# A new order of the same instructions on four engines of a gated cross-attention kernel

## The edit

The calls in the step of each of the four computing engines are put in another order, and so are those of the prologue and the epilogue. The functions that are called, and the instructions in them, stay. On TensorE the parts of group `near[0]` now end within its own step: the last transposes of its scores and the first half's transposed attention move from the next step to the end of this one, and so do the attention's output projection and the transposed residual of `near[-1]`, while queries and values are made one step ahead. A few waits move with their parts, mainly in the setup of the experts' low-rank weights. The rest of the prologues and the epilogues is laid out anew in the same manner and is left out here.

The step of TensorE (the function runs for groups 4 to 29; `near[0]` is the step's own group, `near[-2]` the group two before it):

```diff
@@ -1822,28 +1833,15 @@
             def step(i, first):
                 near = neighbours(i, first)
                 if near[0]:
-                    queries(near[0])
-                if near[-1]:
-                    transpose_scores(near[-1], 1, 2)
-                    transpose_scores(near[-1], 1, 3)
-                    attended_by_token(near[-1], 0)
-                if near[-2]:
-                    attention_transposed(near[-2])
-                if near[0]:
                     scores(near[0], 0)
-                if near[-2]:
-                    attention_output(near[-2])
-                if near[0]:
-                    values(near[0])
-                if near[-2]:
-                    hidden_input(near[-2])
                 if near[-1]:
                     attend(near[-1], 1)
-                if near[0]:
-                    transpose_scores(near[0], 0, 0)
                 if near[-2]:
                     inner(near[-2])
                     hidden_first(near[-2], 0)
+                if near[0]:
+                    transpose_scores(near[0], 0, 0)
+                if near[-2]:
                     hidden_first(near[-2], 1)
                     hidden_second(near[-2], 0)
                 if near[0]:
@@ -1863,15 +1861,31 @@
                     keys(near[1])
                 if near[0]:
                     transpose_scores(near[0], 0, 1)
+                if near[-2]:
+                    hidden_output(near[-2], 2)
+                    hidden_output(near[-2], 3)
+                if near[0]:
                     transpose_scores(near[0], 0, 2)
                     transpose_scores(near[0], 0, 3)
                     transpose_scores(near[0], 1, 0)
-                if near[-2]:
-                    hidden_output(near[-2], 2)
-                    hidden_output(near[-2], 3)
-                if near[0]:
+                if near[1]:
+                    queries(near[1])
+                if near[0]:
+                    transpose_scores(near[0], 1, 1)
                     attend(near[0], 0)
-                    transpose_scores(near[0], 1, 1)
+                if near[-1]:
+                    attention_transposed(near[-1])
+                if near[0]:
+                    transpose_scores(near[0], 1, 2)
+                if near[1]:
+                    values(near[1])
+                if near[-1]:
+                    attention_output(near[-1])
+                if near[0]:
+                    transpose_scores(near[0], 1, 3)
+                    attended_by_token(near[0], 0)
+                if near[-1]:
+                    hidden_input(near[-1])
 
             def bias_table():
```

The step of VectorE:

```diff
@@ -1255,58 +1258,62 @@
                 near = neighbours(i, first)
                 if near[0]:
                     add_bias(near[0], 0, 0)
+                    row_maxima(near[0], 0, 0)
                     add_bias(near[0], 0, 1)
                 if near[-2]:
-                    first_residual(near[-2])
-                if near[0]:
-                    row_maxima(near[0], 0, 0)
+                    inner_low(near[-2])
+                if near[0]:
                     add_bias(near[0], 0, 2)
                     row_maxima(near[0], 0, 1)
+                    add_bias(near[0], 0, 3)
+                    row_maxima(near[0], 0, 2)
                 if near[-2]:
-                    hidden_input_low(near[-2])
-                if near[0]:
-                    add_bias(near[0], 0, 3)
-                    values(near[0])
-                if near[-2]:
-                    inner_low(near[-2])
-                if near[0]:
-                    row_maxima(near[0], 0, 2)
+                    hidden_sum(near[-2], 0)
+                if near[0]:
                     row_maxima(near[0], 0, 3)
                 if near[-2]:
-                    hidden_sum(near[-2], 0)
+                    hidden_sum(near[-2], 1)
                 if near[0]:
                     add_bias(near[0], 1, 0)
+                    add_bias(near[0], 1, 1)
+                    row_maxima(near[0], 1, 0)
+                    add_bias(near[0], 1, 2)
                 if near[-2]:
-                    hidden_sum(near[-2], 1)
-                if near[0]:
-                    add_bias(near[0], 1, 1)
-                    add_bias(near[0], 1, 2)
-                    row_maxima(near[0], 1, 0)
+                    hidden_sum(near[-2], 2)
+                if near[0]:
                     add_bias(near[0], 1, 3)
                 if near[-2]:
-                    hidden_sum(near[-2], 2)
+                    hidden_sum(near[-2], 3)
+                if near[0]:
+                    row_maxima(near[0], 1, 1)
                 if near[-1]:
                     normalise(near[-1], 1)
                 if near[-2]:
-                    hidden_sum(near[-2], 3)
                     second_statistics(near[-2])
-                if near[0]:
-                    row_maxima(near[0], 1, 1)
+                if near[1]:
+                    keys_low(near[1], 0)
+                if near[-2]:
+                    second_residual(near[-2])
+                if near[0]:
                     row_maxima(near[0], 1, 2)
+                if near[1]:
+                    queries_low(near[1])
+                if near[0]:
+                    row_maxima(near[0], 1, 3)
```

The start of TensorE's prologue, and the waits that were moved with it:

```diff
@@ -1893,141 +1907,141 @@
                 queries(whole[0])
                 values(whole[0])
                 scores(whole[0], 0)
+                lora_means()
                 first_expert_means(0)
                 transpose_scores(whole[0], 0, 0)
-                lora_means()
+                first_expert(0)
                 scores(whole[0], 1)
+                keys(whole[1])
+                queries(whole[1])
                 first_expert_means(1)
-                keys(whole[1])
-                first_expert(0)
                 transpose_scores(whole[0], 0, 1)
+                transpose_scores(whole[0], 0, 2)
+                first_expert(1)
+                transpose_scores(whole[0], 0, 3)
                 values(whole[1])
-                first_expert(1)
-                transpose_scores(whole[0], 0, 2)
-                transpose_scores(whole[0], 0, 3)
+                attend(whole[0], 0)
                 transpose_scores(whole[0], 1, 0)
                 transpose_scores(whole[0], 1, 1)
...
@@ -1604,6 +1611,8 @@
 
             def values(group):
                 g, par, half = group
+                if isinstance(g, int):
+                    pe.wait_ge(ctx_lo, g + 1)
                 if isinstance(g, int) and g < 3:
                     if g > 0:
                         pe.wait_ge(v_evac, g)
@@ -1619,6 +1628,8 @@
                 if isinstance(g, int) and g == 0:
                     pe.wait_ge(q_split, 2)
                 if isinstance(g, int) and g == 1:
+                    pe.wait_ge(w0_ready, 2)
+                if isinstance(g, int) and g == 2:
                     pe.wait_ge(w0_ready, 4)
                 if isinstance(g, int) and g < 3:
                     if g > 0:
@@ -1785,7 +1796,7 @@
 
             def lora_means():
                 pe.wait_ge(setup_la, 64)
-                pe.wait_ge(w0_row, 1)
+                pe.wait_ge(bias_row_ready, 1)
                 for c in range(DC):
                     last = nc.tensor.matmul(o_bank[:, 256:256 + 2 * RANK], mean_neg[:, :],
                                             la_raw[:, c, :, :].rearrange("p e r -> p (e r)"),
@@ -1797,9 +1808,9 @@
                 pe.wait_ge(const_ready, 9)
                 pe.wait_ge(setup_wi, 16)
                 if f == 0:
-                    pe.wait_ge(bias_row_ready, 1)
+                    pe.wait_ge(la_ready, 1)
                 if f == 1:
-                    pe.wait_ge(la_ready, 1)
+                    pe.wait_ge(w0_ready, 2)
                 for c in range(DC):
                     last = nc.tensor.matmul(o_bank[0:2 * RANK, :], mean_sel[:, :], wi_raw[:, c, half_f],
                                             start=(c == 0), stop=(c == DC - 1))
@@ -1811,10 +1822,10 @@
                 pe.wait_ge(la_centre, 3)
                 if f == 0:
                     pe.wait_ge(q_lo, 1)
+                    pe.wait_ge(w0_row, 1)
+                if f == 1:
+                    pe.wait_ge(q_lo, 2)
                     pe.wait_ge(w0_row, 2)
-                if f == 1:
-                    pe.wait_ge(w0_ready, 2)
-                    pe.wait_ge(w0_ready, 2)
                 for c, bank_ in ((0, o_bank), (1, y_bank)):
                     nc.tensor.matmul(bank_[:, :], la_row[:, c * P:(c + 1) * P], lb_row[:, half_f],
                                      start=True, stop=True).then_inc(w0_psum, 1)
```

ScalarE's step, and a wait of `context_high`:

```diff
@@ -637,6 +637,8 @@
                 act.wait_ge(ctx_loaded[par], 16 * (half + 1))
                 if from_group(g, 1):
                     act.wait_ge(v_done, g)
+                    if isinstance(g, int):
+                        act.wait_ge(k_done, g)
                 act.activation(CTX[0][:, :, :], CT[:, par, :, :], ACT.Copy).then_inc(ctx_hi, 1)
 
```

(136 more changed lines are left out.)

492 lines of the change are left out of this document (243 added, 249 removed).

## What the kernel has to compute

```python
def xattn(src, dst, mask, Wq, Wk, Wv, Wo, rel_bias):      # H = 16, D_K = 16
    q = (dst @ Wq.T).reshape(B, T_q, H, D_K)
    k = (src @ Wk.T).reshape(B, T_k, H, D_K)
    v = (src @ Wv.T).reshape(B, T_k, H, D_K)
    scores = einsum('bqhd,bkhd->bhqk', q, k) + rel_bias[:, rp_bucket][None]
    scores = where(mask, scores, -1e9)
    out = einsum('bhqk,bkhd->bqhd', softmax(scores), v).reshape(B, T_q, 256)
    return out @ Wo.T

def expert(h, wi, wo, A, Bm):                              # 256 -> 1024 -> 256, rank 16
    inter = relu(h @ wi.T + (h @ A.T) @ Bm.T)
    return inter @ wo.T

x = x + tanh(g_xattn) * xattn(ctx, layernorm(x), mask, Wq, Wk, Wv, Wo, rel_bias)
x = x + tanh(g_ffn) * sum(top_k_values[k] * expert(layernorm(x), wi, wo, A[k], Bm[k]) for k in range(2))
```

## Baseline

| what | before |
| --- | --- |
| median of three runs | 993.94 us |
| the profiled execution's own time | 995.29 us |
| its span in the trace | 993.6 us |
| TensorE matmuls (PE) busy | 958.1 us, 96% |
| VectorE (DVE) busy | 724.6 us, 73% |
| GpSimd (POOL) busy | 567.9 us, 57% |
| ScalarE (ACT) busy | 553.9 us, 56% |
| PE busy from 0 to 25 us | 11.13 us |
| PE busy from 25 to 50 us | 23.45 us |
| PE busy from 50 to 75 us | 21.41 us |
| PE busy from 300 to 500 us | 197.01 us |
| PE busy from 950 to 994 us | 39.01 us |
| mean granted TensorE clock | 0.991 |

### Profiler output for the unedited kernel

How to read it: one execution, slowest core, us unless ns; L and a number is a source line. 1 busy time by engine, 2 the same in 40 slices (tenths; PEclk the granted TensorE clock), 3 DMA queues, 4 the chain that set the end, 5 groups by cost and what they waited for, 6 DMA issues and landing times.

```text
span 993.6 us, 27929 instructions
## 1 busy us (share of the span) xinstructions
PE 958.1 (96%) x10458; PEld 888.1 (89%) x10458; DVE 724.6 (73%) x1444; ACT 553.9 (56%) x1004; POOL 567.9 (57%) x593
## 2 busy tenths in 40 slices
PE   4989999999999999999999999999999999999998
PEld 3579999999999999999999999999999999999998
DVE  3899777777777777777777777777787777788653
ACT  2365655555655555655555655555655555655554
POOL 3566665555665555665555765555765565765434
PEclk8799999999999999999999999999999999999999
DMA  7411111101111101111101111101111101100000
GB/s 215 148 39 50 60 50 58 46 31 56 58 48 55 45 29 56 58 48 55 46 27 58 58 48 48 52 26 58 58 48 47 54 26 58 60 18 23 23 22 22
DMA packets 54704, 51.71 MB, mean 52 GB/s; under 512 B 4978, under 2 KB 54258, under 8 KB 54658
## 3 DMA queue, kind: packets, MB, share of 16 engines
q1 hardware_dynamic: 53794, 51.08, 16.6%
q10 hardware_dynamic: 864, 0.00, 0.0%
HBM read 42.63 MB, written 8.44 MB: 51 GB/s over the span
## 4 chain that ended last, share of the span: by engine, by line
PE 85%; DVE 6%; ACT 4%; issue 2%; DMA 1%; SPq 1%; POOL 0%; ACTq 0%; DVEq 0%; POOLq 0%
PE i L1754 18%; PE y L1780 18%; PE s L1669 9%; PE o L1684 6%; PE y L1580 5%; PE i L1570 4%; PE y L1570 4%; PE i L1580 4%; PE i L1768 3%; PE y L1589 3%; PE y L1725 3%; PE s L1651 2%; DVE O_lo L1092 2%; DVE Q_lo L1092 2%; ACT Q_hi L664 2%
## 5 line engine op out<-in xcount | busy, mean ns | idle before, releaser
L465 POOL TENSOR_TENSOR T<-T,top 128x512 f32<-128x512 f32 x256 | 262.7, 1042 | 311.2 <-DVE top L1076 311.0
L675 ACT ACTIVATE PT<-s 128x512 f32<-128x512 f32 x256 | 146.8, 599 | 121.5 <-PE o L1684 66.4
L472 POOL TENSOR_TENSOR H_lo<-hf,H_hi 128x512 fp32r<-128x512 f32 x128 | 164.3, 1305 | 86.3 <-ACT H_hi L731 86.1
L1067 DVE SCALAR_TENSOR_TENSOR T<-s,rstd,bias 128x512 f32<-128x512 f32 x256 | 185.4, 744 | 2.6 <-PE s L1651 1.5
L1076 DVE TENSOR_REDUCE top<-T 128x4 f32<-128x512 f32 x256 | 167.5, 673 | 1.1
L1754 PE MATMUL i<-XT_lo,wi_hi 128*128 128x256 f32 x500 | 143.2, 286 | 0.2 <-DVE hf L1149 0.2
L1780 PE MATMUL y<-wf_hi,H_lo 128*128 128x256 f32 x496 | 141.6, 285 | 0.0
L1669 PE MATMUL s<-ident,T 128*128 128x128 f32 x1024 | 138.5, 276 | 3.1 <-POOL T L465 3.1
L1754 PE MATMUL i<-XT_hi,wi_lo 128*128 128x256 f32 x500 | 139.7, 279 | 0.0
L1754 PE MATMUL i<-XT_hi,wi_hi 128*128 128x256 f32 x500 | 139.4, 279 | 0.0
L1780 PE MATMUL y<-wf_lo,H_hi 128*128 128x256 f32 x496 | 138.9, 280 | 0.0
(11 more groups left out here) (183 smaller groups left out, 2251.2 us busy)
## 6 DMA issues: line engine op xcount, KB each, us to landing
CT<-ctx_t SPq DMA_DIRECT2D x32, 256.0 KB, 2.9
XL<-x_t SPq DMA_DIRECT2D x32, 256.0 KB, 2.8
XS<-x SPq DMA_DIRECT2D x32, 256.0 KB, 3.0
X<-x SPq DMA_DIRECT2D x32, 256.0 KB, 3.5
out<-X SPq DMA_DIRECT2D x32, 256.0 KB, 2.2
MB<-mask_scratch SPq DMA_DIRECT2D x32, 128.0 KB, 3.0
bias<-bias_scratch SPq DMA_DIRECT2D x4, 256.0 KB, 4.8
wi_raw<-wi_t SPq DMA_DIRECT2D x1, 1024.0 KB, 8.9
```

What stands on the lines that cost most here:

```text
L465: nc.gpsimd.tensor_tensor(T[:, b, j, :, :], T[:, b, j, :, :], top[:, b, j, :].unsqueeze(2).broadcast_to([P, 4, SEQ]), ALU.subtract).then_i ...
L472: nc.gpsimd.tensor_tensor(HS[1][:, 2 * n:2 * n + 2, :], hf[:, n % 2, :].rearrange("p (f t) -> p f t", f=2), HS[0][:, 2 * n:2 * n + 2, :].b ...
L675: act.activation(PT[:, j, :], s_bank[j][:, :], ACT.Exp).then_inc(exp_done, 1)
L1067: nc.vector.scalar_tensor_tensor(out=T[:, b, j, :, :].rearrange("p i k -> p (i k)"), in0=s_bank[j][:, :], scalar=rstd1[:, par, b:b + 1], i ...
```

## Measured

The kernel now needs 1.7% less time.

The changed kernel takes 976.58 us, median of four runs from 975.32 to 978.27 us, against 994.14 us before (four runs): a ratio of 0.9825 with a 95% interval from 0.9806 to 0.9844. The profiled execution took 976.37 us with a span of 974.6 us, 19.0 us shorter than before; the granted TensorE clock was 0.993, against 0.991. The medians are 17.6 us apart and not 19.0, as the profiled execution of the kernel before, with 995.29 us, was slower than its median.

The account below looks back on a forecast made before the run. TensorE was taken to bound the kernel, so only holes could be won: 0.5 us a step over 26 steps gives 13 us, both ends 3 us, 994 - 13 - 3 = 978 us, 80% between 964 and 994 us.

Parts of the forecast that it names:

- TensorE bounds the kernel, and only holes can be won: Whole kernel: TensorE is busy nearly all of the span, the order removes none of its work; one step takes 29.93 us.
- Two stops of 0.35 us each, 0.7 us a step: Bank y chain: transposed attention waits for Q_lo, output projection for O_lo; 0.2 us each by records, 0.35 us in all.
- The new order fills both: Both stops: about 1.4 us needed behind the queries is covered; nearly 2 us stands behind the transposed attention against about 1.2.
- 0.2 us a step lost at the second scores: First to second scores: distance shrinks about 3 us; VectorE needs 5.0 to 5.5 us, TensorE has about 5.4 us other work.
- its thin margins: Residual chain, in the shadow of VectorE's row maxima: margins of 0.2 to 0.5 us.
- 26 steps at 0.5 us, 13 us: Steps: 0.7 us won at the stops less 0.2 us at the second scores, 0.5 us a step, 13 us over 26.
- 3 us from both ends: Prologue and epilogue: 3 us won together; PE idles about 19 us in the first 75 us, much of it on loads.
- The other side, an operation of VectorE late in every step: Second scores and residual chain late by 0.744 us, holes give back only 0.25 us: 1007 us; chance of slower 0.14.

## Afterwards

### Why the prediction was right, and which of its sizes were wrong

**The main cause.** The change took 0.73 us out of each of 26 steps, 19 us in all, because TensorE hardly stands still any more in the chain queries, transposed attention, output projection. These use one PSUM bank in turn, and between them ScalarE and VectorE must each read it. Before, TensorE waited 10.8 us for Q_lo and O_lo by the records, and lost 0.95 us a step with the slow starts; the changed kernel loses 0.24 us there, 0.71 us less. With 0.44 us of TensorE's work taken out of the first gap alone, a step grew by 0.43 us and the kernel to 989.27 us. With the values (1.42 us) taken out of the second gap alone, it grew by 0.98 us and the kernel to 1002.34 us. Neither run touched another engine. The rest of the step changed by about 0.3 us in either direction, which cancels: four transposes of scores directly behind the attention, twice a step at 0.59 instead of 0.44 us, are gone, and the transposes of the residual now wait for VectorE.

**TensorE bounds the kernel, and only holes can be won: right.** It has the same 10458 matmuls and went from 96% to 97% busy; the step's holes paid for the whole gain.

**Two stops of 0.35 us each, 0.7 us a step: right in kind, too small.** They measure 0.95 us a step: holes of 0.70 us, with the start of the transposed attention in them, and 0.25 us for the slow first matmuls of the projection. The records of waits show only 0.4 us of it, as a matmul counts as busy for 0.28 us while the next could start after 0.12 us.

**The new order fills both: right for the second, nearly for the first.** The second gap has 0.44 + 1.42 = 1.86 us of work for 1.40 us of waiting, and O_lo is ready 0.25 to 0.34 us before the projection's first matmul starts. The first has 0.44 + 1.01 = 1.45 us for 1.49 us and is a little short: the transposed attention still starts 0.15 us behind Q_lo in every step, as where its wait is recorded. Of the 0.24 us left there about 0.12 us is this wait, and the rest goes with the attention's narrow matmuls in front. With the values in the first gap and the attention in the second, the first wait was gone, but the projection started 0.05 us behind O_lo in every step, and the kernel took 976.87 us, no less.

**0.2 us a step lost at the second scores: wrong.** The changed kernel has no recorded wait there, and little to spare: the second scores start 0.09 to 0.15 us behind the last of the four bias additions in every step, and 3.3 us behind it before. VectorE's four bias additions and what lies between them were done in the time that TensorE spent on the attention, the inner product and the hidden layer. A new loss of about the same size, 0.28 us a step, stood elsewhere: the transposed residual takes 0.63 instead of 0.44 us in one step of the trace, as it starts 0.06 us behind VectorE's residual in every step. The prediction had named this chain among its thin margins.

**26 steps at 0.5 us, 13 us: too small.** It was 26 x 0.73 = 19 us, since the stops were larger and the second scores cost nothing. The late residual, which costs what had been put on the second scores, is paid by the transposes that no longer stand behind the attention; the prediction had no term for these.

**3 us from both ends: wrong.** Up to the inner product of group 2 the gain is 0.07 us, and from group 28 to the end the changed kernel is 0.13 us slower (87.21 against 87.08 us). The first of these is less certain than it looks, as the changed kernel and five more with the same prologue took between 130.00 and 133.00 us up to this point. In the first 75 us TensorE idles as long as before: 20.1 us against 19.0. It waits for loads of the mask, the query weights and the low-rank weights, which an order on the computing engines doesn't bring sooner. The two errors, 6 us too little and 3 us too much, cancel in part: 978 us were forecast and 976.58 us measured. That it came so close is in part luck.

**The other side, an operation of VectorE late in every step: not what happened, but near.** With VectorE's statistics placed in front of O_lo, and TensorE's order in the step left alone, the kernel took 988.94 us: 0.46 us a step back, of the 0.73 won. The gain needs both, work in TensorE's gap and a VectorE that delivers within it.

**What stays open.** The new orders of ScalarE, VectorE and GpSimd don't shorten the two stops by themselves: with both gaps given nearly their old room on TensorE alone, and the other engines left as changed, the two stops cost 1.09 us a step, against 0.95 us before with 0.14 us more work in the second gap. That kernel took 1002.41 us, as it also had a third stop of 0.43 us a step in front of the queries. The other half wasn't tried: TensorE's new order on the old orders of the others, so how far it would get without them isn't known.

The Trainium skill's page "Perfetto Trace Analysis", section "Optimizing Tensor Performance", says that independent groups of matmuls should rotate through PSUM banks, so that the evacuation of one overlaps the next. The trace agrees: the chain itself stays in bank `y`, as all eight banks are in use, and what hides its evacuations is work for the banks `s`, `i` and `o`, here 1.86 us of it over 1.40 us.

### What to carry to other kernels

When an engine is busy 96% of the time and each step has a serial chain through one buffer, compare for every link the other engines' time with the bound engine's own independent work in that gap. Fill each gap past that time with something to spare: 1.45 us of work left a short wait behind 1.49 us and behind 1.40 us, and 1.86 us left none. Look at every link of the chain when moving a part, since work put in one gap is missing in another: four transposes of 0.44 us moved from in front of the queries to behind them opened a stop of 0.43 us a step there. A stop costs more than its recorded wait, and a short one has no record at all, so measure it from start to start.

### What the runs showed of the hardware

- A stop of TensorE costs a slow start on top: twelve matmuls of 256 columns took 1.67 or 1.68 us behind a recorded wait for one of their inputs and 1.42 us without one, in all kernels here. A recorded wait of 0.2 us a step in the run with VectorE's statistics first cost 0.46 us. Counted from its first start to that of the transposes behind it, the projection took 1.51 us there and 1.41 us in the changed kernel, so about 0.1 us of the 0.25 us is slower issue; the rest, by estimate, is overlap that is lost, as a record of 0.28 us is normally followed after 0.12 us.
- A wait that has no record shows by its distance. Wherever it is recorded, the transposed attention starts 0.144 to 0.148 us behind the end of Q_lo, and the projection 0.053 to 0.057 us behind the end of O_lo. The changed kernel has the first distance in all its steps without a record of a wait.
- A change from the attention's narrow matmuls (128x32) to full ones costs 0.15 us, by the ends of the records, where no input is late: four transposes took 0.59 instead of 0.44 us directly behind the attention, in the kernel before. The same is seen behind the scores (32 rows), where two matmuls of the hidden layer took 0.44 instead of 0.23 us. The Trainium skill's page "TensorEngine Tiling (Array Packing)", section "Tiling Modes", says that a change of tiling mode drains TensorE; the trace agrees with that, and no run here took the drain apart from the load of the weights.

```profile
542.57 0.23 PE i L1779 x2
...
543.23 0.71 PE s L1662 x23
543.95 0.44 PE i L1779 x2
```

These rows are of the changed kernel's chain of waits: the same two matmuls, in front of the scores and behind them.
